# Running rows in eight buffers, scaling banks filled in pairs, and a last group of four, two and two tiles

## What was changed

1. Four more buffers of running rows (`rch4` to `rch7`, in the region of `act[7]`) serve chunks 128 to 239, the projection's groups 0 to 6. Loads there run seven chunks ahead of the chunk just stored, instead of three. `row_buf` and `row_use` count buffers and uses.
2. In the convolution one step fills column blocks `gi` and `gi + 4` together: their matmuls alternate between two row quadrants and the banks 7 and 3, and the pair starts once every scaling of earlier pairs is done.
3. The second FFN's last group has units of four, two and two tiles; for its last two chunks both biases are added first.

```diff
+    g.rch += [at(f"rch{4 + k}", 8192 * 7 + 2048 * k, [128, 512], F32) for k in range(4)]
...
-    g.s_rl = [sem(f"s_rl{k}") for k in range(4)]
-    g.s_st = [sem(f"s_st{k}") for k in range(4)]
+    g.s_rl = [sem(f"s_rl{k}") for k in range(8)]
+    g.s_st = [sem(f"s_st{k}") for k in range(8)]
...
-        for tiles in ((pairs if og == 7 else ((0, 1), (2, 3, 4), (5, 6, 7)) if og == 0 else thirds) if k == 1 else halves):
+        for tiles in ((pairs if og == 7 else ((0, 1), (2, 3, 4), (5, 6, 7)) if og == 0 else thirds) if k == 1 else
+                      ((0, 1, 2, 3), (4, 5), (6, 7)) if og == 7 else halves):
...
 def in_bank(kk, gi):
-    return 7 if kk >= 14 or gi % 2 == 0 else 3
+    return 7 if kk >= 14 or gi < 4 else 3
+
+def row_buf(M):
+    return M % 8 if 128 <= M < 240 else M % 4
+
+def row_use(M):
+    if M < 128:
+        return M // 4 + 1
+    if M < 240:
+        return (M - 128) // 8 + (33 if M % 8 < 4 else 1)
+    return 47 + (M - 240) // 4
...
     load_bias(16)
-    for M in range(128, 132):
+    for M in range(128, 136):
         load_r(M)
     for M in range(128, 256):
         og, i = r_index(M)
         e.wait_ge(g.s_ep, M + 1)
-        e.dma_start(out=g.r_scr.ap()[i, og], in_=g.rch[M % 4][:]).then_inc(g.s_st[M % 4], 16)
+        e.dma_start(out=g.r_scr.ap()[i, og], in_=g.rch[row_buf(M)][:]).then_inc(g.s_st[row_buf(M)], 16)
         if M >= 129:
             slot_stored(M - 1)
             e.wait_ge(g.s_bn, M)
-            load_r(M + 3)
+            if M <= 236:
+                load_r(M + 7)
+            elif M > 240:
+                load_r(M + 3)
...
-    def in_scale(kk, z, gi, bank):
-        e.wait_ge(g.s_ins, 8 * kk + gi + 1)
+    def in_scale(kk, z, gi, bank, place=None):
+        e.wait_ge(g.s_ins, 8 * kk + (gi if place is None else place) + 1)
...
             if og >= 4 and i >= 2:
-                for gi in (2 * og - 8, 2 * og - 7):
-                    in_scale(i - 2, g.act[i - 2], gi, in_bank(i - 2, gi))
+                for gi in (og - 4, og):
+                    in_scale(i - 2, g.act[i - 2], gi, in_bank(i - 2, gi), 2 * (og - 4) + gi // 4)
...
-    epilogue_parts(V, len(V) - 1, 256, 0, 12)
+    for u in range(2):
+        ffn_epilogue(0, 382 + u, 256, 7, V[-1][2][u], 0)
+    for u in range(2):
+        for part in (1, 2):
+            ffn_epilogue(part, 382 + u, 256, 7, V[-1][2][u], 0)
...
+    def in_scale_pair(kk, gi):
+        e.wait_ge(g.s_rT, kk + 1)
+        if kk or gi:
+            e.wait_ge(g.s_im, 8 * kk + 2 * gi)
+        for cc in range(4):
+            for half in range(2):
+                q, c = divmod(4 * (gi + 4 * half) + cc, 8)
+                mm = e.matmul(PB[in_bank(kk, gi + 4 * half)][:, cc * 128:(cc + 1) * 128],
+                              g.ics4[32 * q:32 * q + 8, c * 128:(c + 1) * 128],
+                              g.routT[kk][32 * q:32 * q + 8, :], start=True, stop=True)
+                if cc == 3:
+                    mm.then_inc(g.s_ins, 1)
...
             if og >= 4 and i >= 2:
-                in_scales(i - 2, i - 2, (2 * og - 8, 2 * og - 7))
+                in_scale_pair(i - 2, og - 4)
```

More of the change, by code:

```diff
@@ L487, in load_r @@
         og, i = r_index(M)
-        e.dma_start(out=g.rch[M % 4][:], in_=g.r_scr.ap()[i, og]).then_inc(g.s_rl[M % 4], 16)
+        e.dma_start(out=g.rch[row_buf(M)][:], in_=g.r_scr.ap()[i, og]).then_inc(g.s_rl[row_buf(M)], 16)
     def slot_stored(M):
-        e.wait_ge(g.s_st[M % 4], 16 * (M // 4 + 1))
+        e.wait_ge(g.s_st[row_buf(M)], 16 * row_use(M))
     e.wait_ge(g.s_cv, 128)
@@ L536, in sync_prog @@
         e.dma_start(out=g.x_out.ap()[s, P * 128:(P + 1) * 128, og * 512:(og + 1) * 512],
-                    in_=g.rch[M % 4][:]).then_inc(g.s_st[M % 4], 16)
+                    in_=g.rch[row_buf(M)][:]).then_inc(g.s_st[row_buf(M)], 16)
         if M >= 257 and M + 3 < 384:
@@ L1093, in ffn_epilogue @@
     def ffn_epilogue(part, M, M0, og, b, tile):
-        r = g.rch[M % 4]
+        r = g.rch[row_buf(M)]
         if part == 0:
-            e.wait_ge(g.s_rl[M % 4], 16 * (M // 4 + 1))
+            e.wait_ge(g.s_rl[row_buf(M)], 16 * row_use(M))
             e.wait_ge(g.s_bias, 16 * (M // 8 + 1 if M0 == 0 else (M - M0) // 8 + 17))
@@ L1235, in proj_stats @@
         e.wait_ge(g.s_ep, M + 1)
-        e.bn_stats(g.st6[:, i * 48 + 6 * og:i * 48 + 6 * og + 6], g.rch[M % 4][:]).then_inc(g.s_bn, 1)
+        e.bn_stats(g.st6[:, i * 48 + 6 * og:i * 48 + 6 * og + 6], g.rch[row_buf(M)][:]).then_inc(g.s_bn, 1)
         if og == 7:
```

## What the kernel has to compute

```python
x = x + conv(layernorm(x))          # S4 kernel K, causal convolution along the 4096 columns, + D * u
x = x + ffn(layernorm(x))
x = x + attention(layernorm(x))     # 2 positions along the attended axis, 8192 batch rows, 32 heads, 8 kv heads
x = x + ffn(layernorm(x))

def ffn(x):
    routing = softmax(x @ gate_w.T)               # 8 experts
    in_scale = routing @ in_channel_scale         # [rows, 4096]
    out_scale = routing @ out_channel_scale       # [rows, 4096]
    return x * in_scale @ sign(weight).T * out_scale + bias
```

## Baseline

| what | value |
|---|---|
| median of 3 runs | 4161.92 us (4159.83 to 4165.54) |
| the profiled execution | 4156.04 us, span of its slowest core 4154.2 us |
| TensorE busy | 3907.3 us, 94% of the span; mean granted clock 0.974 |
| VectorE busy | 1599.6 us, 39% |
| ScalarE busy | 1110.4 us, 27% |
| projection's matmuls | L1606 456.0 us, L1625 126.7 us busy |
| input scale's matmuls in 100 to 830 us | L1360 x512, 41.7 us busy |
| chain that ended last | PE 86%, DMA 8%, DVE 2%, ACT 2%, issue 2% |

### Profiler output for the unedited kernel

How to read it: one execution, slowest core, us unless ns; L and a number is a source line. 1 busy time by engine, 2 the same in 40 slices (tenths; PEclk the granted TensorE clock), 3 DMA queues, 4 the chain that set the end, 5 groups by cost and what they waited for, 6 DMA issues and landing times.

```text
span 4154.2 us, 55942 instructions; the slowest of 8 cores (4137.7 to 4154.2 us)
## 1 busy us (share of the span) xinstructions
PE 3907.3 (94%) x20216; PEld 1803.7 (43%) x20216; DVE 1599.6 (39%) x2533; ACT 1110.4 (27%) x1160; POOL 234.8 (6%) x449
## 2 busy tenths in 40 slices
PE   5999989999999996999999999999767899999999
PEld 3555534444444443444444444444323344444444
DVE  5666633433444343002222245445434334423222
ACT  3444433333334333000000000000133434332331
POOL 0000000000000000000000100000000000000000
PEclk9999989999999998999999999999888999999999
DMA  5888765677778766444444476776653767766674
GB/s 145 205 203 198 190 135 122 149 148 164 169 194 195 160 170 170 81 76 75 73 76 75 78 151 150 171 186 147 176 153 101 182 162 183 162 146 146 148 167 107
DMA packets 368556, 611.62 MB, mean 147 GB/s; under 512 B 158050, under 2 KB 158370, under 8 KB 366242
## 3 DMA queue, kind: packets, MB, share of 16 engines
q0 software_dynamic: 62736, 226.78, 33.5%
q1 hardware_dynamic: 271250, 314.15, 26.2%
q10 hardware_dynamic: 34304, 67.12, 5.1%
HBM read 666.91 MB, written 134.23 MB: 193 GB/s over the span
## 4 chain that ended last, share of the span: by engine, by line
PE 86%; DMA 8%; DVE 2%; ACT 2%; issue 2%; ACTq 0%; SPq 0%; DVEq 0%; POOLq 0%
PE PB L1414 40%; PE PB L1492 18%; PE PB L1382 11%; PE PB L1606 9%; DMA rq<-r_scr 2%; PE PB L1360 2%; DMA rh<-r_scr 2%; DMA rch<-r_scr 2%; PE PB L1402 1%; DMA r_scr<-rch 1%; PE PB L1429 1%; PE PB L1625 1%; ACT lnc L773 1%; DMA ring<-wffn_pk 1%; DVE rch L1228 0%
## 5 line engine op out<-in xcount | busy, mean ns | idle before, releaser
L1414 PE MATMUL PB<-ring,act 128*128 128x512 bf16 x8192 | 1835.8, 383 | 34.5 <-ACT osc L736 13.4
L1414 PEld LDWEIGHTS PB<-ring,act 128*128 128x128 bf16 x8192 | 788.1, 98 | 999.5 <-issue 98.6
L1492 PE MATMUL PB<-act,wa 128*128 128x512 bf16 x3584 | 785.1, 381 | 3.6 <-DVE act L1130 3.6
L1492 PEld LDWEIGHTS PB<-act,wa 128*128 128x128 bf16 x3584 | 352.0, 98 | 429.7 <-issue 11.3
L1382 PE MATMUL PB<-ttoep,lnT 128*128 128x512 bf16 (+3 forms) x2304 | 470.8, 363 | 3.1 <-ACT ttoep L709 3.1
L1606 PE MATMUL PB<-ring,act 128*128 128x512 bf16 x2048 | 456.0, 383 | 6.2 <-DVE rch L1228 6.0
L1102 DVE TENSOR_TENSOR PB<-PB,osc 128x512 f32<-128x512 f32 x256 | 177.5, 693 | 626.3 <-PE PB L1414 626.2
L1382 PEld LDWEIGHTS PB<-ttoep,lnT 128*128 128x128 bf16 x2304 | 219.0, 98 | 248.4 <-issue 8.6
L723 ACT ACTIVATE ring<-ring 128x2048 bf16<-128x2048 bf16 x128 | 242.3, 1913 | 252.0 <-DMA ring<-wffn_pk 245.6
L1606 PEld LDWEIGHTS PB<-ring,act 128*128 128x128 bf16 x2048 | 199.8, 99 | 246.5 <-issue 15.7
L732 ACT ACTIVATE ring<-ring 128x2048 bf16<-128x2048 bf16 x128 | 242.2, 1913 | 234.6 <-DMA ring<-wffn_pk 226.3
(11 more groups left out here) (142 smaller groups left out, 1943.9 us busy)
## 6 DMA issues: line engine op xcount, KB each, us to landing
ring<-wffn_pk POOLq DMA_DIRECT2D x256, 512.0 KB, 9.1
rch<-r_scr SPq DMA_DIRECT2D x384, 256.0 KB, 4.2
r_scr<-rch SPq DMA_DIRECT2D x256, 256.0 KB, 4.4
wa<-wqkv_pk POOLq DMA_DIRECT2D x112, 512.0 KB, 5.3
xb<-x_in SPq DMA_DIRECT2D x16, 2048.0 KB, 12.6
r_scr<-xb SPq DMA_DIRECT2D x128, 256.0 KB, 3.6
rh<-r_scr ACTq DMA_DIRECT2D x32, 1024.0 KB, 7.1
rq<-r_scr ACTq DMA_DIRECT2D x64, 512.0 KB, 4.3
```

Source lines behind the costliest of these rows:

```text
L1414: mm = e.matmul(PB[b][:], z[:, c * 128:(c + 1) * 128], g.ring[k][:, cc * 512:(cc + 1) * 512], start=(c == 0), stop=(c == CH - 1))
L1492: mm = e.matmul(PB[a_order(h, hp) % 6][:], g.wa[a_slot(n)][:, cc * 128:(cc + 1) * 128], mov, start=(c == 0), stop=(c == CH - 1))
```

## Forecast, written ahead of the run

The prediction took TensorE, busy 94% of the span, to bound the kernel where the change acts. 4161.9 - 27 - 7 - 3 = 4125, raised to 4128 us for a lower granted clock; range 4114 to 4146.

## Timing with the edit

The edit saved 1.7% of the run time.

The kernel with the change takes 0.983 of the time before (95% interval 0.9805 to 0.9853): 4091.5 and 4093.6 us in two runs against 4159.8 to 4167.6 us. That is about 71 us less, with 61 to 81 us in the interval, where 34 us were forecast. In some executions one die ran at a lower granted clock, the profiled one among them (cores 0 to 3); all that is read from it here comes from cores 4 to 7, of 4082.9 to 4090.2 us.

A forecast was written before the change was run, and what follows sets the result against it.

The forecast's parts named there:

- The projection: Groups 0 to 5: eight buffers, loads four chunks further ahead, end TensorE's waits, minus 23; next group boundary about 4: minus 27.
- where the prediction feared to lose some: Whole kernel: a little of the closed waits may return as a lower granted clock, so 4128 us instead of 4125.
- a third price, in group 7: Projection's last group: it keeps four buffers and its waits, with no gain counted.
- The mechanism: Projection: with four buffers the load of rows M+3 follows addition M, so rows are still in flight; about 4 us per group.
- The convolution: 56 steps of eight 8-row matmuls, 0.54 us each: two quadrants overlap at best to half, minus 15; a quarter taken, minus 7.
- The tail: Kernel end: with two last chunks and biases added beforehand, VectorE ends about 2.3 us behind TensorE, not 5.4: minus 3.
- The rival that would have made it slower: Convolution: pairs wait for both earlier scalings; VectorE lagging 1.4 us in 42 steps costs 59 us, about 4184; slower 0.03.

## Afterwards

### Why the forecast gain was too small

The prediction, 4128 us in a range of 4114 to 4146, took the right parts and the right direction and mis-sized the largest one. The kernel took 0.983 of the time before, 4092 us, which is below the range: about 71 us less where 34 were forecast.

The main cause of the outcome is the earlier issue of the loads of running rows in the projection. Put into the kernel before by itself, it takes it from about 4162 to 4103 and 4110 us and the projection's groups 0 to 6 from 523.9 to 483.5 us. With eight buffers but the loads issued three chunks ahead as before, those groups take 528.4 us; with four ahead, 509.5 us; with seven, 483.5 us.

- **The projection was forecast at minus 27 us; it gave minus 51. This is the step that failed: it counted only TensorE's waits for additions.** The waits themselves were sized about right: 28.4 us in groups 0 to 6, mean of the eight cores. A wait has a second price, in the units behind it, 12.0 us on the same mean. In core 4 of the kernel before, 31.0 us of waits stood in groups 0 to 6, and the matmul units that followed were 11.1 us longer: 32 matmuls took 7.07 us without a wait and 8.75 to 10.01 us behind one of 4.1 to 5.8 us, at a mean granted clock of 0.74 in one of them, part of it at the lower level of 1.2 GHz. The changed kernel has no such wait in cores 4 to 7, and a granted clock of 1.00 over the whole stretch in core 4. So clock was won where the prediction feared to lose some.
- **The late additions also had a third price, in group 7, which the prediction put at nothing.** The code there keeps four buffers, but VectorE comes into it late. Its last addition of group 6 started 2.6 us after group 7 did, and starts 6.4 us ahead of it now; the weight sums and statistics behind it move with it, TensorE's first wait for normalised rows fell from 14.1 to 4.9 us, and the group from 163.3 to 152.4 us. With the waits of groups 0 to 6 removed in another way (the kernel before with weight loads of 64 instead of 2048 columns), the last addition of group 6 started with group 7 and this group still took 161.9 us, so it is the additions' lead that counts here and not TensorE's waits.
- **The mechanism was half told.** The prediction said that a load is issued only after an addition three chunks earlier, which is right. It didn't say why one such load should outlast 7 us of matmuls, as their median is 3.9 us. The chain of waits holds the answer: one took 12.88 us, issued beside weight loads. With weight loads of 64 instead of 2048 columns the longest load of running rows fell from 15.4 to 6.3 us, and the groups took 483.5 us with the old four buffers and the old order. That is one run, but all eight of its cores are without these waits. The page "DMA: Bandwidth & Descriptors" of the Trainium skill, section "Queues, rings and completion order", says that each engine takes turns between the queues it has work for, a packet at a time. The longer landing beside weight loads agrees with that; no run here shows the turns themselves.
- **The convolution was forecast at minus 7; it gave minus 11.8.** The prediction took a quarter of the slot's 0.54 us off, afraid of the weight loads. The slot went to 0.33 us, 0.21 us in each of 56 steps, 12 us. With the same alternation of banks inside one row quadrant it was 0.55 us and the stage 511.7 us, so the gain needs the two quadrants. "TensorE: Matmul & The Clock Gate" of the Trainium skill, section "Part 3: Packing small matmuls — row/col tiling", says that a weight load overlaps with matmuls in flight only where the row group differs. The two slots agree with it; no run here separates the weight loads' part from that of the matmuls.
- **The tail was forecast at minus 3 and gave minus 3.0:** VectorE ends 2.35 us behind TensorE in place of 5.4, and 5.36 again with the last group as before.
- **The rival that would have made it slower did not come.** It had TensorE wait for both scalings of the pair before. In cores 4 to 7 of the changed kernel the paired matmuls wait for VectorE in none of the 56 steps.

That the second FFN was 2.5 us longer in the changed kernel is scatter as far as the runs tell: in three other kernels with the last group in units of four, two and two it took 1038.3 to 1039.6 us, against 1038.8 to 1040.0 in four kernels without. Open is why the clock fell in some waits and not in others, and whether the late loads meet the weight loads at the DMA engines or at the memory.

### What to carry to other kernels

Price an idle gap of TensorE by the distance to the next unhindered unit, not by the gap: here 31 us of gaps in one core cost it 42 us in the same groups, and VectorE's lateness cost another 11 us in the next. Size a prefetch distance by the slowest landing in the stretch, not by the median, and by all that is consumed in a burst: a median of 3.9 us hid landings up to 15.4 us, and four chunks ahead only moved the wait to the next unit. More buffers without an earlier issue brought nothing; what they are for is to let the load be issued earlier.

### What the runs showed of the hardware that was not expected

- In one core of the kernel before, a wait of TensorE of 4.1 to 5.8 us was followed by a unit of 32 matmuls that was 1.7 to 2.9 us longer, and one of 3.3 us by a unit of 256 that was 1.7 us longer, while behind waits of 0.5, 1.0 and 3.0 us the unit of 32 took the usual 7.07 us.
- Eight matmuls of 8 rows by 128 columns take 0.55 us in one row quadrant and 0.33 us alternating between two, about 1.7 times as fast, with the same number of weight loads and alternating banks in both.
- Loads of 256 KB issued by SyncE in the projection have a median landing of 3.9 us with full weight loads beside them and with weight loads of a thirty-second of the size; the longest falls from 15.4 to 6.3 us.
